# An adaLN transformer block: the setup rebuilt around a grouped first norm, early low-rank factors, and two quarters of Wv Wo behind U of tiles 0 and 1

### Which function is being tuned?

```python
mod = (silu(c) @ wmod).reshape(8, 6, 1, 512)
sa, ca, ga, sb, cb, gb = (mod[:, n] for n in range(6))
ga, gb = [(2 * (g >= 0) - 1) * maximum(abs(g), 0.25) for g in (ga, gb)]
h = layernorm(x) * (1 + ca) + sa
# attn: q, k, v of h; windows of 128 rows, one each 64 rows; softmax(q k / sqrt(32)) v;
# the mean over the windows that hold a row; then @ Wo + bo
x = x + ga * attn(h, Wq, bq, Wk, bk, Wv, bv, Wo, bo)
h = layernorm(x) * (1 + cb) + sb
# ffn: h @ (W + up_aux @ lora_up @ lora_down @ down_aux).T + b
return x + gb * ffn(h)
```

### What was edited?

SyncE loads in another order, and Wv and Wo go to places of their own in `x_sb`. The first norm of tiles 0 to 3 goes as one group: four buffers, four banks, and one operation per chunk of 128 columns of D for all four tiles. Tiles 4 to 7 are normalised on ScalarE. CB and SB are multiplied on GpSimd and summed on ScalarE. High and low parts of Wv and Wo, and of Wq and Wk, are made by one operation each. U of tiles 0 to 3, the low-rank factors and the product with bv stand ahead of the loop, which starts at step 0; quarters 2 and 3 of Wv Wo stand behind U of tiles 0 and 1.

```diff
-WARM = 10
+WARM = 18
-        steps = range(FIRST, LAST + 1)
+        steps = range(0, LAST + 1)
 # SyncE
+                load_vo(0), load_vo(1), load_mod(SA, mod_1)
+                sp.wait_ge(mod_made, summed[CA])
+                load_mod(GA, mod_0)
+                sp.wait_ge(qk_lo, CH + 1)
+                load_mod(CB, late_w[0])
...
+                sp.wait_ge(vo_lo, 2)
+                for t in range(GROUP, 2 * GROUP):
+                    load_x(t)
+                sp.wait_ge(vo_lo, CH)
+                load_mod(SB, late_w[1])
+                sp.wait_ge(mod_made, summed[SA])
+                load_mod(GB, mod_1)
 # TensorE
+                value_weights(0)
+                for t in range(GROUP):
+                    transpose_group(t)
                 value_weights(1)
...
+                pe.wait_ge(g_lo, CH)
+                for t in range(GROUP):
+                    if t >= 2:
+                        pe.wait_ge(u_lo, t - 1)
+                    project(t, range(CH)).then_inc(u_made, 1)
+                    if t + 2 < CH:
+                        value_weights(t + 2)
...
+                row_product(bv_rep, lambda w, j: ff_w[:, w, j, :], bank_y[:], bvo_made)
+                transpose_n1(GROUP)
+                transpose_n1(GROUP + 1)
 # ScalarE
+                def modulate_group(k):
+                    act.activation(group_t[k][:], group_t[k][:], ACT.Identity, bias=modc[:, SA, k:k + 1],
+                                   scale=modc[:, CA, k:k + 1]).then_inc(g_made, 1)
+                    act.wait_ge(g_made, k + 1)
+                    high(hT[:, HI, k, HALF:HALF + GROUP * P], group_t[k][:], g_hi)
+                def late_sums(n):
+                    for k in range(CH):
+                        act.wait_ge(late_mult, n * CH + k + 1)
+                        act.activation(late_w[n][:, k, :], late_w[n][:, k, :], ACT.Copy,
+                                       accum_out=modc[:, LATE_ORDER[n], k:k + 1]).then_inc(late_made, 1)
+                for k in range(CH):
+                    modulate_group(k)
...
+                late_sums(0)
+                high_u(0)
...
+                normalise1(GROUP)
+                normalise1(GROUP + 1)
+                high_u(3)
+                late_sums(1)
 # VectorE
+                low_group(0), low_group(1), modulation(GA, mod_0, range(0, 2)), low_group(2), low_group(3)
+                modulation(GA, mod_0, range(2, CH))
...
+                low_u(0)
+                group_variances(1)
+                low_u(1)
+                dve.wait_ge(group_rstd, 2)
+                gate_vo(0), gate_vo(1), low_u(2), gate_vo(2), gate_vo(3)    # gate_vo: waits for vo_made, then as before
+                modulation(GB, mod_1)
+                low_u(3)
...
                     if s == 0:
+                        low_h1(GROUP)
                         low_values(0)
-                        modulation(SB, stage[:, 0])
...
+                        low_h1(GROUP + 1), low_h1(GROUP + 2), low_h1(GROUP + 3)
-                    if s == -2:
-                        modulation(CB, stage[:, 0])
 # GpSimd
+                def late_products(n):
+                    pool.wait_ge(in_mod[LATE_ORDER[n]], 16)
+                    for k in range(CH):
+                        pool.tensor_tensor(late_w[n][:, k, :], late_w[n][:, k, :], silu_row[:],
+                                           ALU.mult).then_inc(late_mult, 1)
+                late_products(0)
+                late_products(1)
+                rstd_group(1)
+                for n in range(CH):
+                    split_gated_vo(n)
```

More of the change, by code:

```diff
@@ L127, in adaln_block_program @@
         as_cols = lambda row: row.rearrange("p (c m) -> p c m", c=CH)
+        as_row = lambda tile: tile.rearrange("p c m -> p (c m)")
         silu_rep = as_cols(junk[:])
-        Z_REP, GA_REP, DOWN, UP, LORA_UP, GB_REP, GB_ROW = range(RING, N - 1)
-        z_rep, ga_rep, gb_rep = [as_cols(x_sb[:, t, :]) for t in (Z_REP, GA_REP, GB_REP)]
-        down_sb, upT_sb, up_raw = x_sb[0:DDIM, DOWN, :], x_sb[0:UDIM, UP, :], x_sb[0:LORA, LORA_UP, :]
+        z_rep, ga_rep, gb_rep = as_cols(n1[:]), as_cols(n4[:]), as_cols(mod_1[:, 2])
+        down_sb, upT_sb = r1_row[0:DDIM], junk[0:UDIM]
+        late_w = x_sb[:, RING + GROUP:N, :], x_sb[:, RING:RING + GROUP, :]
         lora_in, lora_out = [h2T[0:LORA, 1, w].rearrange("p c m -> p (c m)") for w in (LO, HI)]
-        gb_row = x_sb[:, GB_ROW, :]
-        bvo_row = stage[:, 0, 0, :]
+        bvo_row, gb_row = mod_1[:, 0], mod_1[:, 1]
+        vo_gated = soft_row, n2[:], n3[:], soft_row
         ub_parts, z_parts = gate_row[:], z_row[:]
[L138 to L144, removed]
+        m_banks = bank_x, bank_u, bank_t2, bank_s
+        vo_banks = bank_s, bank_o, bank_y, bank_v
+        group_n = n1[:], n2[:], n3[:], n4[:]
+        group_t = bank_t1, bank_x, bank_u, bank_t2
+        ff_banks = bank_x, bank_o, bank_x, bank_o
         in_qk, in_vo = [[sem(f"in_{n}{j}") for j in range(CH)] for n in ("qk", "vo")]
@@ L251, in _ @@
+                sp.wait_ge(silu_row_made, 1)
+                sp.dma_start(down_sb, down_aux).then_inc(in_down, 16)
+                sp.dma_start(upT_sb, up_auxT).then_inc(in_up, 16)
                 sp.dma_start(ld_cols[:], down_cols).then_inc(in_lora, 16)
                 sp.dma_start(lu_cols[:], up_cols).then_inc(in_lora, 16)
[L253 to L259, removed]
@@ L272, in _ @@
-                sp.wait_ge(wv_lo, CH)
-                sp.wait_ge(wo_lo, CH)
-                load_x(N - 1)
+                sp.wait_ge(late_made, 2 * CH)
+                for t in range(RING, N):
+                    load_x(t)
                 sp.wait_ge(mod_made, summed[GB])
[L276 to L281, removed]
@@ L332, in row_product @@
                     last.then_inc(made, 1)
[L334 to L345, removed]
                 pe.wait_ge(id_made, 1)
@@ L374, in _ @@
                 pe.wait_ge(silu_taken, 1)
[L375 to L381, removed]
+                pe.wait_ge(z_taken, 1)
+                pe.wait_ge(ub_taken, 1)
+                for w, o in ((HI, bank_t1), (LO, bank_v)):
                     row = slice(w * HALF, w * HALF + 1)
@@ L387, in _, with value_weights @@
                     last.then_inc(cols_made, 1)
-                value_weights(1)
[L389 to L400, removed]
-                pe.wait_ge(kap_taken, 2)
-                row_from(ga_rep, bank_u, rep_made, ROW_GA, row_made)
-                value_weights(3)
-                def ff_weights(n):
-                    if n == 0:
-                        pe.wait_ge(lora_split, 2)
-                        pe.wait_ge(row_taken, ROW_GB)
-                        pe.wait_ge(z_row_taken, 1)
-                    if n >= 2:
-                        pe.wait_ge(ff_summed, (1, 3)[n - 2])
-                    pe.matmul(ff_banks[n][:], lora_in[:, chunk(n)], lora_out, start=True,
-                              stop=True).then_inc(ff_made, 1)
+                def value_weights(j):
+                    pe.wait_ge(vo_lo, j + 1)
+                    if j == 0:
+                        pe.wait_ge(m_lo, CH)
+                    for n in range(CH):
+                        if j == 0 and vo_banks[n] is bank_v:
+                            pe.wait_ge(ub_set, 2)
+                        last = three(vo_banks[n][:], lambda w: vo_w[:, w, j, chunk(n)], lambda w: ff_w[:, w, j, :],
+                                     j == 0, j == CH - 1)
+                        if j == CH - 1:
+                            last.then_inc(vo_made, 1)
+                value_weights(0)
+                for t in range(GROUP):
+                    transpose_group(t)
+                value_weights(1)
                 def project(t, chunks):
@@ L423, in project, with ff_weights @@
                     return last
+                pe.wait_ge(g_lo, CH)
[5 more added lines that the diff above has]
+                        value_weights(t + 2)
+                    if t == 0:
+                        row_from(z_rep, bank_t2, z_rep_made, 1, z_row_made)
+                    if t == 1:
+                        row_from(ga_rep, bank_t1, rep_made, ROW_GA, row_made)
+                    if t == 2:
+                        pe.wait_ge(row_taken, ROW_GA)
+                        pe.wait_ge(in_lora, 16 * 2)
+                        pe.wait_ge(in_down, 16)
+                        pe.matmul(bank_t1[0:LORA, :], ld_cols[:], down_sb, start=True, stop=True).then_inc(lora_made, 1)
+                pe.wait_ge(z_row_taken, 1)
+                pe.wait_ge(ones_made, 1)
+                pe.wait_ge(z_step, 3)
+                pe.matmul(bank_t2[:, 0:2], ones[:], kap_parts[:], start=True, stop=True).then_inc(kap_summed, 1)
+                pe.wait_ge(vog_made, vo_banks.index(bank_o) + 1)
+                pe.wait_ge(in_up, 16)
+                pe.matmul(bank_o[0:LORA, :], lu_cols[:], upT_sb, start=True, stop=True).then_inc(lora_made, 1)
+                pe.wait_ge(vog_made, vo_banks.index(bank_y) + 1)
```

(220 more changed lines are left out.)

468 lines of the change are left out of this document (170 added, 298 removed).

### Where does the old version spend its time?

The page is one execution under the profiler, slowest core; times in us unless marked ns, Lnnn a source line. Parts: engine busy times, 40 slices in busy tenths (PEclk is TensorE's granted clock), DMA queues, the critical chain, the costliest instruction groups (busy, mean ns, idle before and its releaser), DMA issues.

```text
span 266.8 us, 3868 instructions; the slowest of 8 cores (263.4 to 266.8 us)
## 1 busy us (share of the span) xinstructions
PE 246.0 (92%) x1244; PEld 203.3 (76%) x1244; DVE 212.9 (80%) x560; ACT 143.9 (54%) x390; POOL 83.0 (31%) x90
## 2 busy tenths in 40 slices
PE   7796989879699599999999999999999999999984
PEld 7584767557687488888888888888888887888864
DVE  2489698999999998788797979777576867896764
ACT  4563765496256574736474745654363445446421
POOL 2031001287336645133240505223040413432220
PEclk9999599999799979999999999999999999999999
DMA  6999948844210010101101010101101010110012
GB/s 114 300 323 300 331 109 260 292 153 160 79 41 2 0 39 0 42 2 39 41 2 39 0 42 0 39 1 43 39 0 42 0 39 0 43 39 31 8 42 79
DMA packets 10679, 21.06 MB, mean 79 GB/s; under 512 B 1294, under 2 KB 1550, under 8 KB 10660
## 3 DMA queue, kind: packets, MB, share of 16 engines
q1 hardware_dynamic: 10372, 20.82, 24.9%
q10 hardware_dynamic: 288, 0.01, 0.1%
HBM read 16.63 MB, written 4.19 MB: 78 GB/s over the span
## 4 chain that ended last, share of the span: by engine, by line
PE 67%; DVE 16%; DMA 8%; ACT 5%; issue 3%; SPq 1%; DVEq 0%; ACTq 0%
DMA stage<-wmodT 8%; PE bank_o L306 5%; PE bank_o L308 5%; PE bank_o L307 5%; PE bank_v L306 5%; PE bank_v L307 5%; PE bank_v L308 5%; DVE stage L800 4%; PE bank_t L512 3%; PE bank_s L306 3%; PE bank_s L308 3%; PE bank_s L307 3%; PE bank_y L306 3%; PE bank_y L308 3%; PE bank_y L307 3%
## 5 line engine op out<-in xcount | busy, mean ns | idle before, releaser
L572 ACT ACTIVATE bank_t<-bank_t,modc 128x128 f32<-128x128 f32 x116 | 42.9, 433 | 9.3 <-PE bank_t L318 6.6
L734 ACT ACTIVATE soft<-bank_s,neg_max 64x128 f32<-64x128 f32 x64 | 22.7, 357 | 28.2 <-DVE neg_max L1027 28.0
L1169 POOL TENSOR_TENSOR x_sb<-x_sb,r_row 128x512 f32<-128x512 f32 x16 | 20.8, 1304 | 47.0 <-DVE kap L989 47.0
L1091 POOL TENSOR_TENSOR rstd<-ve,minus_half 128x1 f32<-128x1 f32 x12 | 7.1, 588 | 64.3 <-DVE ve L761 64.3
L306 PE MATMUL bank_v<-vo_w,hT 128*128 128x512 f32 x68 | 26.7, 392 | 0.0
L307 PE MATMUL bank_v<-vo_w,hT 128*128 128x512 f32 x68 | 26.6, 392 | 0.0
L308 PE MATMUL bank_v<-vo_w,hT 128*128 128x512 f32 x68 | 26.5, 390 | 0.0
L563 ACT ACTIVATE pT<-bank_s 128x256 fp32r<-128x256 f32 x16 | 6.1, 384 | 34.6 <-PE bank_s L489 34.6
L306 PE MATMUL bank_o<-ff_w,h2T 128*128 128x512 f32 x60 | 23.8, 396 | 0.9 <-DVE h2T L753 0.9
L308 PE MATMUL bank_o<-ff_w,h2T 128*128 128x512 f32 x60 | 23.4, 390 | 0.0
L307 PE MATMUL bank_o<-ff_w,h2T 128*128 128x512 f32 x60 | 23.4, 389 | 0.0
(11 more groups left out here) (261 smaller groups left out, 706.2 us busy)
## 6 DMA issues: line engine op xcount, KB each, us to landing
stage<-wmodT SPq DMA_DIRECT2D x6, 1024.0 KB, 9.6
x_sb<-x SPq DMA_DIRECT2D x16, 256.0 KB, 6.3
out<-x_sb SPq DMA_DIRECT2D x15, 256.0 KB, 2.1
x_sb<-wv_wo SPq DMA_DIRECT2D x4, 512.0 KB, 12.2
x_sb<-wq_wk SPq DMA_DIRECT2D x3, 512.0 KB, 8.8
stage<-wT SPq DMA_DIRECT2D x1, 1024.0 KB, 11.7
x_sb<-wq_wk SPq DMA_DIRECT2D x2, 256.0 KB, 3.1
r_row<-bo SPq DMA_DIRECT2D x1, 256.0 KB, 8.5
```

The lines of the kernel that those rows point to most:

```text
L572: last = act.activation(bank[:, chunk(k)], bank[:, chunk(k)], ACT.Identity, bias=modc[:, bias, k:k + 1], scale=modc[:, scale, k:k + 1])
L734: last = act.activation(dst[rows, keys], scores[rows, keys], ACT.Exp, bias=neg_max[rows, half + w:half + w + 1], scale=SCALE, accum_out=su ...
L1091: pool.tensor_tensor(rstd1[:, t:t + 1], ve1[:, t:t + 1], minus_half[:, 0:1], ALU.pow).then_inc(rstd1_made, 1)
L1169: pool.tensor_tensor(xt, xt, r1_row[:], ALU.add).then_inc(r1_added, 1)
```

### What were the times without the change?

| | |
|---|---|
| time, median of 3 runs | 269.01 us (268.81 to 270.32) |
| profiled execution, its own time | 268.59 us |
| its span, slowest core (all cores) | 266.8 us (263.4 to 266.8) |
| busy share of the span: TensorE, VectorE, ScalarE, GpSimd | 92%, 80%, 54%, 31% |
| TensorE busy, 100 to 250 us | 149.98 of 150 us |
| read from HBM, written | 16.63 MB, 4.19 MB |

### Did it help?

The edit cost 4.9% of the run time.

The changed kernel takes 281.60 us (median of 4 runs, 281.53 to 282.80), the kernel before 268.91 (267.53 to 270.32) beside it: ratio 1.0493, 95% interval 1.0392 to 1.0594, slower. On a second chip the two took 282.09 and 269.35 us, ratio 1.0461 (1.0398 to 1.0523). The profiled execution took 282.80 us, its slowest core spans 281.0 us (all cores 273.5 to 281.0). In some executions, of either kernel, the cores of one die run at a lower granted clock than the others and the time is some per cent longer.

The account below looks back on a forecast made before the run. The prediction took VectorE to bound the setup up to the first softmax: 7.9 us saved there plus 1.4 in step 0 gives 9.3, less 2 back, so 7.3 off 269.0 is 261.7 us, range 256 to 267.5.

Parts of the forecast that it names:

- VectorE is the fullest engine, and 7.9 us less of it ahead of the first softmax make that softmax as much earlier: Setup up to the first softmax: VectorE is the limit, and work leaving it saves 7.9 us.
- Some 2 us back, since VectorE waits with the gating for the quarters behind U: Setup: gating waits for late Wv Wo quarters, and GpSimd's products disturb VectorE; together some 2 us of gain lost.
- Step 0 gets 1.4 us shorter, by the work that leaves VectorE and comes to it: Loop step 0: sums of 2.8 + 0.7 us leave VectorE, three low parts of h arrive; 1.4 us saved.
- What follows the setup is unchanged: After the setup: nothing changes, so the gain is how much earlier tile 1's exponentials come.
- The way to a slower kernel: Before U of tile 0: CB sums delay ScalarE, then work runs serially at TensorE's lower clock; 271 us, slower 0.10.
- The loads stay ahead: Loads: all still needed, expected to stay ahead of the work; no size given.
- GpSimd and VectorE disturb each other: Setup: GpSimd's eight products, 11.4 us, run while VectorE works and may slow each other; within the 2 us back.

### Why was the prediction wrong?

Forecast were 261.7 us (256 to 267.5) with faster at 0.80; measured were 281.6, a ratio of 1.049. The main cause of the loss is order: the change places three pieces of work so that TensorE has to wait for VectorE, or VectorE for TensorE. They are two quarters of Wv Wo behind U of tiles 0 and 1, the low part of h of tile 5 behind the softmax weights of tile 0, and two sums of the feed-forward weights at the end of step 1. With the three put elsewhere and nothing else changed, the kernel took 272.0 us beside 282.1 for the changed kernel and 269.35 for the one before, so they are 10.1 of the 12.7 us lost on that chip. They do not explain why no gain was left: 272.0 is still 10.3 us above the forecast, and that lies with the first step below.

- **VectorE is the fullest engine, and 7.9 us less of it ahead of the first softmax make that softmax as much earlier - failed.** The work did leave: VectorE's busy time fell from 212.9 to 209.0 us, and from 50 to 70 us it worked only 12.85 of 20 us. But the first exponentials came 4.1 us later (76.8 for 72.6, medians of the eight cores), and with the three orders put right still only 0.8 us earlier (71.8). The premise that the chain of waits passes through VectorE nearly throughout was read too strongly. In the kernel before, on the core that the forecast went by, 27.5 of the 68.9 us up to the first scores lie on VectorE and 21.3 on two loads of wmod (on core 5 it is 45.2 of 71.7 us up to the first exponentials, and 7.8 on loads). The two loads in the chain (start us, us):

```profile
3.07 13.01 DMA stage<-wmodT
...
37.37 8.30 DMA stage<-wmodT
```

In the changed kernel (core 5) the chain up to the first exponentials lies on TensorE for 33.4 of 79.05 us and on VectorE for 26.7: with VectorE's work gone, TensorE and its order were the limit. Work taken off an engine is time saved only as long as that engine stays the limit.
- **Some 2 us back, since VectorE waits with the gating for the quarters behind U - mechanism half seen, mis-sized.** The gating was held back, with the sums of GB, a low part of U and the query biases behind it in VectorE's order. Not foreseen was the other side: without the quarters TensorE had no work for 6.1 us ahead of U of tile 0, and then ran twelve matmuls at 0.43 instead of 0.23 us. With the quarters put back in front of U, that wait went and the first exponentials came 5.3 us earlier (6.9 on the four cores whose clock was not lowered, 6.8 with the other two orders turned as well, on one chip). So this term alone was 5 to 7 us, more than the 2 that were set aside for it and GpSimd together.
- **Step 0 gets 1.4 us shorter, by the work that leaves VectorE and comes to it - failed.** It got 5.0 us longer (20.4 for 15.4). The sum counted VectorE's work and not where it stands. The low part of h of tile 5 stands behind the softmax weights of tile 0; the transposes of tile 7 wait 3.15 us for it, and the values of tile 1 stand behind those transposes and run mostly at the lower of the clock's two levels (granted 0.54 from 84 to 90 us; the levels are 1.2 and 2.4 GHz). With the low part made ahead of the weights, step 0 was 2.9 us shorter (17.2, from 20.1; the sums told of next were moved in both), and still longer than before the change.
- **What follows the setup is unchanged - failed.** Step 1 takes 18.5 us for 13.0. Two of the low-rank products of the feed-forward weights moved to bank_x, which U of tile 5 needs next, and the sum that empties it stood at the end of VectorE's step: TensorE waits 3.5 us, and runs at a granted clock of 0.50 from 104.15 to 110 us. With the two sums behind the maxima instead, step 1 took 14.3 us.
- **The way to a slower kernel (ScalarE held up before U of tile 0 by the sums of CB; 271 us) was not the one taken.** The sums of CB ended at 45.3 us, and ScalarE then waited 6.2 us for TensorE's U of tile 0. The other half of that way, gating, splits on GpSimd and later work one after another, was there, and TensorE did run at the lower clock; its price was too low because the first two steps of the loop were not in it.
- **The loads stay ahead - held for the chain:** from 45.87 us to the exponentials of tile 1 it passes through no load. That GpSimd and VectorE disturb each other was seen as well (below); its share of the time was not isolated.

### What carries over to other kernels?

When a setup is rebuilt, follow each engine's new order through the first steps of the loop as well: for every wait of the engine that is the limit there, ask what else stands ahead of the thing waited for, on the engine that makes it. Work left over for a gap belongs in front of the wait that makes the gap, here the quarters in front of U; behind it, it delays what needs it and leaves the gap. A buffer that gets a second user brings the first user the wait for its emptying, so the emptying must stand early.

### What did the runs show of the hardware?

While GpSimd multiplied wmod by silu(c), some tiny operations of VectorE took over a microsecond. The timeline of the changed kernel (start us, us, engine, line), GpSimd's products and then VectorE:

```profile
37.59 5.86 POOL L1139 TENSOR_TENSOR x_sb<-x_sb,r_row 128x512 f32<-128x512 f32 x4 [12.31 <-DMA x_sb<-wmodT]
...
38.54 1.25 DVE L969 TENSOR_TENSOR z_ca<-bias_products,modc 128x4 f32<-128x4 f32 x1
39.72 1.30 DVE L972 CUSTOM_DVE_ANT_0 bias_prod<-bias_products,modc,bias_sum 128x4 f32<-128x4 f32 x1
...
41.01 0.67 DVE L788 TENSOR_TENSOR hT<-bank_t,hT 128x512 fp32r<-128x512 f32 x1
...
42.21 1.78 DVE L846 CUSTOM_DVE_ANT_0 stage<-stage,r_row 128x512 f32<-128x512 f32 x1
```

and that of the kernel before, with GpSimd idle:

```profile
33.88 0.16 DVE L889 TENSOR_TENSOR z_ca<-bias_products,modc 128x4 f32<-128x4 f32 x1
34.00 0.22 DVE L892 CUSTOM_DVE_ANT_0 bias_prod<-bias_products,modc,bias_sum 128x4 f32<-128x4 f32 x1
```

The same two operations took 1.25 and 1.30 us for 0.16 and 0.22, a sum of wmod 1.78 for 0.68; together 3.3 us longer ((1.25 - 0.16) + (1.30 - 0.22) + (1.78 - 0.68)), all on the way to U of tile 0. The low part of h in between, which reads one of its operands from PSUM, took its usual 0.67. The Trainium skill, GPSIMD Engine Reference, 1. Specifications, says that GpSimd shares its SBUF interfaces with VectorE and contends with VectorE's instructions in a 2-port perf mode or with two SBUF inputs. The trace agrees for these four: the three that stretched read both inputs from SBUF, and the one at 0.67 does not. Beside GpSimd's next products (46.96 to 51.94 us) two operations on 128x4 with a single SBUF input stretched as well, to 1.19 and 1.14 us where the kernel before has 0.16 and 0.17; no run shows in which mode they ran.

TensorE's lower clock came after each of its three long waits (6.1, 3.15 and 3.5 us): the twelve matmuls that begin at 45.87, 85.03 and 104.15 us stand 0.43 us apart for most of their length, 0.23 being the distance at the higher level, so each of these waits cost some 2 us more behind it (12 x 0.20 = 2.4 at most). After a wait of 2.05 us, at 79.70 us, the matmuls kept the higher level.
